# Laying the intermediate tensor x1 out tile by tile in device memory in an eight-core chain of four convolution blocks

**Profile.** How to read it: one execution, slowest core, us unless ns; L and a number is a source line. 1 busy time by engine, 2 the same in 40 slices (tenths; PEclk the granted TensorE clock), 3 DMA queues, 4 the chain that set the end, 5 groups by cost and what they waited for, 6 DMA issues and landing times. The chain is left out here.

```text
span 1909.2 us, 20222 instructions; the slowest of 8 cores (1870.0 to 1909.2 us)
## 1 busy us (share of the span) xinstructions
PE 1608.5 (84%) x6089; PEld 1036.2 (54%) x6089; DVE 1252.6 (66%) x2730; ACT 867.0 (45%) x1568; POOL 606.6 (32%) x645
## 2 busy tenths in 40 slices
PE   7976978999998998997999848777767877699976
PEld 5753644554554554676888635433333433379735
DVE  5526676776776776677666517777667777665585
ACT  3533344454454454333777434344334444444534
POOL 0004334454454451000000014355555555400054
PEclk9887989999999999998999868897887899989988
DMA  8978799999999995202444488698998999800002
GB/s 239 271 183 266 247 295 318 323 327 314 326 335 309 325 322 179 88 0 89 176 177 176 186 237 262 201 321 292 289 319 275 328 325 310 300 1 23 1 1 88
DMA packets 157865, 431.73 MB, mean 226 GB/s; under 512 B 19634, under 2 KB 36659, under 8 KB 156605
## 3 DMA queue, kind: packets, MB, share of 16 engines
q0 software_dynamic: 84096, 306.75, 48.6%
q1 hardware_dynamic: 51935, 84.48, 14.9%
q10 hardware_dynamic: 21726, 39.22, 5.4%
HBM read 374.40 MB, written 55.99 MB: 225 GB/s over the span
## 5 line engine op out<-in xcount | busy, mean ns | idle before, releaser
L816 PE MATMUL ps<-arena,w2s 128*128 128x512 f32 x1152 | 571.1, 643 | 12.2 <-issue 9.2
L663 POOL DMA_INDIRECT arena<-tab,idxw x434 | 408.7, 942 | 460.6 <-DVE arena L1850 316.2
L1850 DVE SCALAR_TENSOR_TENSOR ps<-arena,coefw,ps 128x256 f32<-128x256 f32 x868 | 360.5, 484 | 205.7 <-ACT ps L1303 158.0
L816 PEld LDWEIGHTS ps<-arena,w2s 128*128 128x128 f32 x1152 | 228.9, 209 | 254.7 <-issue 251.4
L1303 ACT ACTIVATE ps<-arena,coefw 128x256 f32<-128x256 f32 x434 | 201.0, 476 | 358.9 <-DMA arena<-tab,idxw 251.6
L792 PE MATMUL ps<-ident,arena 128*128 128x128 f32 x1152 | 182.9, 296 | 189.9 <-DVE arena L1850 129.4
L792 PEld LDWEIGHTS ps<-ident,arena 128*128 128x128 f32 x1152 | 141.8, 151 | 272.6 <-issue 135.0
L1288 ACT ACTIVATE arena<-ps 128x512 f32<-128x512 f32 x288 | 168.2, 585 | 175.4 <-PE ps L792 84.4
L1850 DVE SCALAR_TENSOR_TENSOR arena<-arena,coefw,ps 128x256 f32<-128x256 f32 x434 | 188.3, 475 | 0.2
L706 POOL TENSOR_TENSOR gnt<-gnt,half 128x2 f32<-128x2 f32 (+1 forms) x3 | 3.1, 1029 | 419.3 <-DVE gnt L2267 417.3
L719 PE MATMUL ps<-spare_rounded,w3s_rounded 128*128 128x512 f32 x256 | 114.8, 448 | 5.5 <-ACT w3s_rounded L1407 5.5
(11 more groups left out here) (357 smaller groups left out, 2735.8 us busy)
## 6 DMA issues: line engine op xcount, KB each, us to landing
xbuf<-in_x SPq DMA_DIRECT2D x36, 512.0 KB, 9.4
x<-xbuf ACTq DMA_DIRECT2D x32, 512.0 KB
xbuf<-x SPq DMA_DIRECT2D x8, 2048.0 KB
x<-xbuf ACTq DMA_DIRECT2D x8, 2048.0 KB
xbuf<-in_x SPq DMA_DIRECT2D x7, 2048.0 KB
tab<-hq SPq DMA_DIRECT2D x32, 256.0 KB, 4.8
tab<-arena SPq DMA_DIRECT2D x32, 256.0 KB, 4.0
arena<-tab,idxw POOLq DMA_INDIRECT x434
```

Source lines behind the costliest of these rows:

```text
L663: nc.gpsimd.indirect_dma_start(out=ring[place].rearrange("p a b -> p (a b)"), out_offset=None, in_=tab_rows, in_offset=bass.IndirectOffset ...
L816: mm = pe.matmul(ps[:, 4 + m, :], w2s[:, k, c, m * P:(m + 1) * P], sampT[:, (u * TAPS + k) % 2, c, :], start=(k == 0 and c == 0), stop=(k ...
L1850: step = nc.vector.scalar_tensor_tensor(samp[:, (u * TAPS + k) % 2, s, :] if j == 3 else SUMS[n % 4], ring[PLACES[name][t * UNITS + n]][:, ...
```

**Timings so far.**

| | before |
|---|---|
| time, median of 3 runs | 1922.14 us |
| lowest and highest | 1907.24 and 1931.09 us |
| the profiled execution's own time | 1911.03 us |
| span of its slowest core (core 2) | 1909.2 us |
| spans of the eight cores | 1870.0 to 1909.2 us |
| TensorE busy on core 2 | 1608.5 us (84%) |
| VectorE busy | 1252.6 us (66%) |
| ScalarE busy | 867.0 us (45%) |
| GpSimd busy | 606.6 us (32%) |
| data moved on core 2 | 431.73 MB in 157865 packets, mean 226 GB/s |
| packets under 512 B, under 2 KB, under 8 KB (cumulative) | 19634, 36659, 156605 |

**Reference program.**

```python
# x: (2, 1024, 64, 64) float32
# block 0: 1x1 conv 1024->256, bn, relu; 3x3 conv -> 18 offsets;
#          deformable 3x3 conv 256->256, bn, relu; 1x1 conv 256->1024, bn; + x; relu
x = _L0_conv_ref(x, L0_conv_w1, ...)
# block 1: 1x1 conv, relu; 3x3 conv 256->256, relu; 1x1 conv 256->1024; + x; relu
x = _L1_conv_ref(x, L1_conv_w1, ...)
# block 2: as block 0 with group norms and a sigmoid mask on the samples
x = _L2_conv_ref(x, L2_conv_w1, ...)
# block 3: 1x1 conv, local 3x3 self-attention with 32 heads, 1x1 conv; + x; relu
x = _L3_conv_ref(x, L3_conv_w_conv1, ...)
```

**Patch.** x1 was a (channel, pixel) array: a tile of one channel was 512 pixels, 2048 consecutive bytes, and the next channel stood 16384 bytes further. It becomes an array (tile, partition, channel block, pixel). A tile is then one piece of 2 MB, in which a partition's 8 x 512 floats are 16384 consecutive bytes; a store of two channel blocks writes 4096 consecutive bytes per partition. Number, size, order and waits of the transfers, and their SBUF side, stay as they are.

```diff
-        x1 = nc.dram_tensor("x1", (CIN, PIX), F32, kind="Internal").ap()
+        x1 = nc.dram_tensor("x1", (NT, P, KI, TP), F32, kind="Internal").ap()
...
                 if t >= 2:
                     sp.wait_ge(sem("D_xl"), (t - 1) * KI)
                     sp.wait_ge(sem(f"x_st{v}"), NT * 32 + (t - 2) // 2 * 16 + 16)
-                sp.dma_start(X[v][:, :, :], tile_of(x1, t)).then_inc(sem(f"x_ld{v}"), 16)
+                sp.dma_start(X[v][:, :, :], x1[t]).then_inc(sem(f"x_ld{v}"), 16)
...
                 act.wait_ge(sem("C0_xo"), t * KI + 2 * p + 2)
-                act.dma_start(tile_of(x1, t)[:, 2 * p:2 * p + 2], X[u][:, 2 * p:2 * p + 2, :])\
+                act.dma_start(x1[t][:, 2 * p:2 * p + 2], X[u][:, 2 * p:2 * p + 2, :])\
                     .then_inc(sem(f"x_st{u}"), 16)
```

**Predicted.** TensorE was taken to bound D, TensorE and DMA engines side by side C0. From 1922 us, less 0 in D and 0 to 11 (likeliest 4) in C0, set at 1916 us as the profiled execution took 1911; range 1895 to 1934 us.

**Effect.** Change in run time: +0.9%.

| | before | after |
|---|---|---|
| time, median (lowest to highest), 24 runs each | 1925.56 (1898.39 to 2034.15) us | 1945.03 (1911.92 to 2069.06) us |
| ratio, interval of 95% | | 1.009, 1.0051 to 1.0129 |
| time of the profiled execution | 1911.03 us | 1919.33 us |
| spans of the eight cores | 1870.0 to 1909.2 us | 1882.9 to 1917.5 us |

The kernel became slower by 0.9%, about 17 us (0.009 x 1926). The ratio leaves out the executions in which one die ran at a lower clock; the medians hold them, 13 of the 24 with the change among them, whose other 11 have a median of 1926.96 us.

A forecast was written before the change was run, and what follows sets the result against it.

The forecast's parts named there:

- Loads of x1 in stage D would bring nothing: Stage D, loads of x1: TensorE is busy all the time at full clock, so quicker loads save 0 us.
- Longer packets would save 0 to 11 us: Stage C0, stores of x1: up to a quarter of their 44 us of DMA time saved, likeliest 4 us.
- Stage C2 samples at the same pace without the stores: C2 gathers at 1.99 us each, C0 at 1.92, so x1's stores don't set C0's pace; little saving reaches the end.
- the 3 us in 100 that TensorE was said to leave idle: Stage C0: TensorE busy 96.81 of 100 us, so little of the saved DMA time can reach the end.
- The way to a slower kernel: C0: 4 KB store packets delay gathers by each store's 1.4 us, giving 1966 us; slower by over 2% had chance 0.04.

The follow-up runs named there:

- a layout that halved the slow store packets' excess: Against the kernel before: 4096-byte store packets at a 16384-byte pitch as with the change, but the tile's number chooses the quarter written; ratio 1.0072, finer measure 1911.1 us.

**Why the prediction was wrong.**

The prediction was 1916 us, six less than before, with a range up to 1934 us; the kernel took 1945.03 us in the median of 24 runs, with a ratio of 1.009 (1.0051 to 1.0129) to the kernel before, some 17 us more.

The main cause: with the change a store writes 4096 bytes at every 16384, and stores to such places lengthen the DMA engines' other transfers in stage C0, above all the gathers that set its pace. On a second chip the unaltered change ran at 1.0052 (1.0006 to 1.0097) times the kernel before, and the same change with 2048 unused bytes behind each partition, a pitch of 18432 bytes, at 1.0 (0.9948 to 1.0052). These intervals overlap; the mean span of cores brought to the same clock tells them apart: 1899.2 ± 0.5 us before, 1908.0 ± 1.0 us with the change, 1900.6 ± 0.7 us with the pad. C0's 288 gathers took 610.0 us from first to last with the change and 595.8 us with the pad. A pitch of 8192 bytes was worse: ratio 1.0145 (1.0074 to 1.0216), gathers 620.2 us. On another chip 4096-byte packets at a pitch of 32768 bytes cost nothing (mean span of cores at the same clock 1888.1 ± 1.9 us against 1888.8 ± 1.5 us). The pad also moves the tensors that lie behind x1; the layouts at 8192 and at 32768 bytes don't, and the place of x1's pieces alone made the one slow and left the other as fast as before.

The longer packets and the longer stage agree in size. The gathers' 4096-byte packets took 205.6 ns in the mean with the change and 200.3 ns with the pad. C0 has 288 x 128 = 36864 of them on 16 engines, so 5.3 ns more each are 12.2 us, where 14.2 us were measured. At the 8192-byte pitch it is 11.0 ns and 25.3 us, measured 24.4 us. In the first pair of profiles it is 200.9 against 198.2 ns, 6.2 us, where the stretch of the gathers grew by 8.8 us. With engines that are busy for nearly all of the stage this must nearly come out, so it locates the loss and isn't a second proof of its cause. The stretches are of one execution each; two cores with 633 and 632 us raise the change's 610.0 us, and the many runs put the difference between change and pad at 7.4 us. The whole grew by some 17 us by the ratio and by 8 us in the first pair of profiles (slowest cores 1917.5 and 1909.2 us); on the second chip cores at the same clock differ by 8.8 us. What lies between 9 and 17 us, within an interval that reaches down to 10 us, isn't explained.

Step by step:

- Loads of x1 in stage D would bring nothing: right. First to last load took 152.1 us before and 152.2 us after, with TensorE busy for 100.00 of 100 us in both, though the packets grew from 2048 to 16384 bytes.
- Longer packets would save 0 to 11 us, up to a quarter of the stores' 44 us of engine time: the saving was there and small. A 4096-byte packet takes 159 ns in the median against twice 84 ns, a saving of 5%, or 8192 x 84 ns less 4096 x 159 ns, over 16 engines 2.3 us in all. The slow packets then took it back: their excess was 41 us of one engine, 2.6 us of sixteen. Store time came out even.
- A cost of the place in memory was missing from the sum; it stood at nothing without a reason, as the diff was read for run length alone. This is the step that turned the sign: some 9 us came into C0 with the place, and with a pad of 2048 bytes nearly all of it went (1.4 us left). On this the Trainium skill has a row "HBM row pitch at large powers of two" in "DMA: Bandwidth & Descriptors", section "Latency and other measured facts": copies slow down at row pitches of 2 MiB and more, and it advises to pad the pitch by a few KiB or to lay tiles out contiguously. The pad helped here as well. The contiguous layout was the slow one, at a pitch of 16384 bytes, and the spread one at 32768 bytes was not; the measurements decide.
- Stage C2 samples at the same pace without the stores, so the stores don't set C0's pace: this step failed too, and already as a reading. The rate in C2 was taken as 251 gathers in the 500 us from 1250 to 1750 us. The 251 are all of GpSimd's instructions there, 234 of them gathers, and C2's last gather is issued at 1644.7 us, so the last 105 us of the stretch hold none. The kernel before, core 2, by shorter stretches:

```profile
core 2: us, PE busy (x) PEld busy (x) DVE busy (x) ACT busy (x) POOL busy (x), PEclk, DMA share, GB/s
350.00:450.00 100.00, 96.81 (x315) 54.13 (x314) 69.73 (x163) 47.88 (x95) 46.48 (x52) 0.93 0.99 326
1250.00:1350.00 100.00, 72.32 (x226) 36.47 (x225) 69.54 (x173) 41.06 (x90) 53.04 (x59) 0.86 0.94 307
1350.00:1450.00 100.00, 77.47 (x235) 39.41 (x233) 71.61 (x179) 39.93 (x86) 55.47 (x60) 0.83 0.90 294
1450.00:1550.00 100.00, 77.88 (x244) 39.19 (x244) 75.44 (x187) 46.35 (x97) 56.12 (x63) 0.88 0.95 315
1550.00:1650.00 100.00, 75.61 (x246) 38.39 (x246) 77.47 (x191) 46.63 (x98) 56.03 (x61) 0.93 0.97 326
1650.00:1750.00 100.00, 85.91 (x447) 71.74 (x446) 61.16 (x133) 34.30 (x55) 9.85 (x10) 0.90 0.14 48
```

  The DMA engines are busy for 0.90 to 0.97 in C2 as well, and GpSimd has 59 to 63 instructions in 100 us against 52. From the first to the last of a stage's 288 gathers it is 497.8 us in C2 and 587.0 us in C0 (means of the cores), 1.73 and 2.05 us each: where the transfers of x and x1 are missing, sampling is 15% faster, though its TensorE clock is lower. The run that tests it agrees. With 7/8 of the x1 store bytes left out, the kernel before became 24 us faster, of the 38 us of engine time that were taken away; C0's gathers went from 587.0 to 570.7 us, and a gather's last packet came 6.8 us after its issue instead of 7.7 us. And the 3 us in 100 that TensorE was said to leave idle are of C0's fullest stretch; in the four others of 100 us between 250 and 750 us it is 6 to 12. This is the path by which every nanosecond that a gather's packet becomes longer reaches the end.
- The way to a slower kernel, that longer store packets hold the engines and delay the gathers, with 1966 us: direction right by luck, mechanism wrong. A running store did take more of the engines, 4.8 instead of 3.7 of 16, and 2.9 with 1024-byte pieces. The Trainium skill states in "DMA: Bandwidth & Descriptors", section "Queues, rings and completion order", that each engine takes the queues in turn, a whole packet at a time; the trace agrees in direction, as the share grows with the length of the pieces. But with the 32768-byte pitch the share was the same 4.7 and nothing was lost, and with 1024-byte pieces nothing was won. What a store takes sooner, the gathers get back after it.

What stays open is why those places are slow. Pitch alone isn't the rule: the kernel before also had 16384 bytes between rows, with 2048-byte pieces, and no slow packets (mean 84.2 ns). The slow cases write a quarter or a half of each 16384 bytes, the others an eighth, or go at a pitch that is no power of two. In the traces a store is slow where it runs beside one of the neighbour core that stands an even number of places away in the order of stores (35 of 55 such overlaps, 3 of 83 at an odd number, with the change), which speaks for a meeting of the two cores by address. But a layout that halved the slow store packets' excess kept the loss (ratio 1.0072, 1.0021 to 1.0123), so this doesn't account for the time. The gathers' packets became longer both beside a core's own stores (189 ns with the change, 176 ns with the pad) and outside them (211 and 208 ns). The second may be the other cores' stores; this was argued, not tested.

**What to carry to other kernels.**

A layout change of a tensor in device memory alters two things, the run length and the pitch; read both from the diff, and where packets are 2048 bytes or more already, expect little from longer ones (5% for a byte here). Where the DMA engines are busy for nearly all of a stage and an engine waits for them, count on half or more of every transfer's time reaching the end (24 of 38 us here), however far it is from the chain of waits. Before two stages are called equally fast, look at where the work in each stretch begins and ends. Compare packet lengths in the trace, their tail and those of the other queues, not only counts and shares: the slow place showed first as 159 ns packets with a twentieth above 220 ns, and a pad of 2048 bytes for each partition took nearly all of the loss away.

**What the runs showed of the hardware.**

- Stores of 4096-byte pieces at a pitch of 16384 or 8192 bytes lengthened other transfers: gather packets 205.6 and 211.3 ns in the mean against 200.3 ns at 18432 bytes.
- The time of a store of 512 KB varied with what the neighbour core stored: in the trace of the change 26 stores had mean packets of over 190 ns, up to 294 ns, while most stood at 159 ns, and each of the 26 had a store of the neighbour core within 2 us. With the pad no store had a mean over 190 ns.
- Packet times of stores were 46 ns for 1024 bytes, 84 ns for 2048 and 159 ns for 4096: 22, 24 and 26 GB/s for an engine.
